# A Mamba audio tower on one core: convolution and silu two phases ahead, three table loads per phase, and jobs spread over all sixteen steps

## The chip, the cores and the metric

The kernel runs on one core of a Trainium2 chip. The metric is the device time of one execution in microseconds (us). All engines of the core are used: TensorE (PE in the profile), VectorE (DVE), ScalarE (ACT), GpSimd (POOL) and the DMA queue of SyncE (SP).

## What is computed

Input `x` is 64 sequences of 750 frames of 64 features. Three frames are spliced to one token, so that there are 64 x 250 tokens of 192 features, projected to 128. Then a bidirectional Mamba block and a normalised residual follow (the third part of the reference, the small network, adds its result to columns 128 to 143 of a tensor that has 128, so that what it returns is its normalised input, and the kernel adds just that):

```python
h = tok_ref(x, weight, bias)                       # [64, 250, 128]
h = h + attn_ref(layernorm(h), ...)                # both directions
h = h + ffn_ref(layernorm(h), W, b)
# one direction of attn_ref
xi, z = split(einsum('bld,ed->ble', x, in_proj))   # 256 + 256
xc = silu(causal_conv(xi, 4 taps) + conv_b)
dt, Bm, Cm = split(einsum('ble,fe->blf', xc, x_proj), [8, 24])
delta = softplus(einsum('blr,er->ble', dt, dt_w) + dt_b)
def step(h, inp):                                  # 16 states per channel
    h = exp(dt_[..., None] * A) * h + dt_[..., None] * bt[:, None, :] * xt[..., None]
    return h, einsum('bdn,bn->bd', h, ct)
y = (scan(step) + xc * Dv) * silu(z)
return einsum('ble,de->bld', y, out_proj)
```

## The kernel before

**Tiling.** The 64 sequences are worked in 32 chunks of two (500 tokens). Each chunk has two phases, d = 0 forward and d = 1 backward, so there are 64 phases. I call a phase of d = 0 even and one of d = 1 odd. Within a phase there are 16 steps k, one for each unit n: a unit is a pair of states r (8 pairs, r = k // 2) for one half db of the 256 channels (db = k % 2), 128 partitions by 2 x 500 elements.

**One unit passes four engines.** ScalarE makes the decays `da` of the unit (`decay`, two exps). TensorE fills a `g_ps` buffer (two of them) with the second input of the recurrence (`fill_g`). VectorE runs the scan (`scan`, L972) into the ring `hc` of five. GpSimd multiplies the result by C (`times_c`, L873). TensorE adds the product up, transposed, in `y_ps` (`add_up`, LAG = 3 steps later). The pair decides how `g_ps` is filled. *Direct*: two bf16 matmuls spread B over the partitions (L496, L497), and VectorE multiplies by `u` = delta * xc (`times_b`, L959). *Turned*: ScalarE scales the transposed u by B in eight activations per pair (`make_w`, L672) and TensorE transposes it back. *Diagonal*: TensorE multiplies the transposed u with a matrix that carries B on its diagonal and is brought in by DMA (L491).

**The front of the next phase and the tail of the last chunk** are jobs put between the units: convolution (`conv`, four parts of two matmuls), gate projection (`gates`), `xproj`, delta projection (`dt_proj`), transposes of B and u (`turn_b`, `turn_u`), the way back of y (`y_back`), output projection (`out_proj`), token projection (`tokens`) and the layer norms. Each PSUM job uses one of two banks, `m_ps`, and waits until the job that had the bank before has been read (`drained`).

**The order is written out by hand.** Each engine has its own in-order queue, and the constants at the file's top say at which step k (or at which (d, k)) a job stands in it. ScalarE's functions need tables: silu has one, softplus one and exp one. `load_set` puts a load in the queue, and a first silu brings one of its own.

Of the kernel before, what the change touches and what calls it, by code (L numbers as in the profile page):

```python
# [5 lines left out]
F32 = mybir.dt.float32  # L6
# [18 lines left out]
RING = 5  # L25
# [3 lines left out]
XR = 3 * 2 * NS + RANK  # L29
DT0 = 3 * 2 * NS  # L30
BANK = 512
# [4 lines left out]
DA_AHEAD = 3  # L36
LAG = 3
# [3 lines left out]
CONV, GATES, XPROJ, DT, SOFTPLUS, BT, Y0, Y1, U0, U1, UT0, UT1, PARTS, GATED0, GATED1 = 0, 4, 5, 6, 7, 6, 8, 9, 9, 10, 12, 13, 7, 10, 11  # L41
YT = (2, 3)
# [12 lines left out]
DIAG = 5  # L55
DIAG_DONE = 2 * DIAG + 2
DIAG_LOAD = 13
READY = TURNED + [DIAG]


def w_ops(table, m, k):

    found = []
    for r in sorted(table):
        for phase, at in ((m, k), (m + 1, k - UNITS)):
            done = 0
            for step, count in table[r]:
                if step == at and phase < PHASES:
                    found += [(phase, r, n) for n in range(done, done + count)]
                done += count  # L70
    return found


def w_before(table):

    found = []
    for r in sorted(table):
        done = 0
        for step, count in table[r]:
            if step < 0:  # L80
                found += [(0, r, n) for n in range(done, done + count)]
            done += count
    return found
# [18 lines left out]
def front_jobs(m):  # L102
    return [(CONV + 1, ("conv", m, 0)), (CONV + 3, ("conv", m, 1)), (GATES, ("gate", m, 0)), (GATES, ("gate", m, 1)),
            (XPROJ, ("xproj", m, 0)), (BT, ("bt", m, 0)), (DT, ("dt", m, 0)), (DT, ("dt", m, 1))]


def all_jobs():


    jobs = [("tokens", 0, 0), ("turn", 0, 0)] + [j for _, j in front_jobs(0)]  # L110
    jobs += [("ut", 0, 0), ("ut", 0, 1), ("tokens", 1, 0)]
    for m in range(PHASES):
        i, d = divmod(m, 2)
        steps = front_jobs(m + 1) if m + 1 < PHASES else []
        steps += [(Y0, ("y", m - 1, 0)), (Y1, ("y", m - 1, 1))] if m > 0 else []
        steps += [(UT0, ("ut", m + 1, 0)), (UT1, ("ut", m + 1, 1))] if m + 1 < PHASES else []
        steps += [(TURN[1], ("turn", i + 1, 0))] if TURN[0] == d and i + 1 < NCH else []
        steps += [(TAIL0[1], ("tail", i - 1, 0))] if TAIL0[0] == d and i > 0 else []
        steps += [(TAIL1[1], ("tail", i - 1, 1))] if TAIL1[0] == d and i > 0 else []
        steps += [(TOKENS[1], ("tokens", i + 2, 0))] if TOKENS[0] == d and i + 2 < NCH else []  # L120
        jobs += [j for _, j in sorted(steps, key=lambda s: s[0])]
# [6 lines left out]
def bank_of(*j):  # L128
    return JOB[j] % 2
# [6 lines left out]
def drained_at(*j):  # L136
    return JOB[j] // 2 + 1


def audio_tower_kernel(nc, x_t, tok_w, tok_b, dirs, ln_g, ln_b, eye, eye3, minus_eye, out):  # L140


    with ExitStack() as ctx:
# [28 lines left out]
        zt = sb("zt", [128, SC, TW])  # L172
# [28 lines left out]
        diag = sb("diag", [TP, 2, NT, TP])  # L201
        diag_rows = nc.dram_tensor("diag_rows", (TP, 2 * NT * TP), F32, kind="Internal").ap()
# [7 lines left out]
        loaded = sem("loaded")  # L210
# [6 lines left out]
        diag_written = sem("diag_written")  # L217
        diag_ready = sem("diag_ready")
# [31 lines left out]
        loads = []  # L250
        for d, (in_w, conv_w, conv_b, xproj_w, dt_w, dt_b, a_log, d_skip, out_w) in enumerate(dirs):
            loads += [(xiw[d], in_w[:, 0:DI]), (inw[d][:], in_w[:, DI:2 * DI]), (cwb[:, d], conv_w.partition_broadcast(128)), (convb[:, d], conv_b),
                      (xpw[:, d], xproj_w), (dtw[DT0:XR, d], dt_w), (dtb[:, d], dt_b), (a_neg[:, d], a_log),
                      (dskip[:, d], d_skip), (outw[:, d], out_w)]
        loads += [(eyes[:], eye3), (lng[:], ln_g.partition_broadcast(TP)), (lnb[:], ln_b.partition_broadcast(TP))]
        LOADED = 16 * len(loads)
        SETUP_DVE = 1 + RING + 1 + 1 + 2 * TAPS + 1 + 4
# [21 lines left out]
        def _(sp):  # L279
# [3 lines left out]
            for dst, src in loads:  # L283
                sp.dma_start(dst, src).then_inc(loaded, 16)
# [9 lines left out]
            def write_c(m):  # L294
# [33 lines left out]
            sp.wait_ge(setup_dve, 2 + RING)  # L328
            sp.dma_start(diag_rows, da[RING - 1][0:TP, :]).then_inc(diag_zeroed, 16)
            fetch(1)  # L330
            write_c(0)
            sp.wait_ge(diag_zeroed, 16)
            write_diag(0)
            fetch(2)
            sp.wait_ge(setup_dve, SETUP_DVE)
            for pair in range(CRING):
                spread_c(pair)
            load_diag(0)
            for m in range(PHASES):
                i, d = divmod(m, 2)  # L340
                for k in range(UNITS):
                    if i > 0 and (d, k) == STORE:
                        store(i - 1)
                    if k == XPROJ + 1 and m + 1 < PHASES:
                        write_c(m + 1)
                        write_diag(m + 1)
                    if k == DIAG_LOAD and m + 1 < PHASES:
                        load_diag(m + 1)
# [3 lines left out]
                    if (d, k) == TOKENS and i + 3 < NCH:  # L352
# [6 lines left out]
        def _(pe):  # L359
            def bank(*j):  # L360

                if JOB[j] >= 2:
# [30 lines left out]
            def conv(p, db, part):  # L393
# [5 lines left out]
                for k in range(2 * part, 2 * part + 2):  # L399
                    moving = zt[:, :, k:k + T] if d == 0 else zt[:, :, TW - 1 - k:TW - 1 - k - T:-1]  # L400
# [5 lines left out]
            def gates(p, db):  # L406
                d = p % 2
                m = bank("gate", p, db)
                moving = zt[:, :, PAD:PAD + T] if d == 0 else zt[:, :, PAD + T - 1:PAD - 1:-1]
# [11 lines left out]
            def dt_proj(p, db):  # L421
                wait_drained(pe, "xproj", p, 0)
                m = bank("dt", p, db)
                pe.matmul(m[:, 0:TC], dtw[DT0:XR, p % 2, db * 128:(db + 1) * 128], dbl[p % 2][DT0:XR, :],  # L424
# [42 lines left out]
            def fill_g(n):  # L467
# [46 lines left out]
            pe.wait_ge(setup_dve, 1)  # L514
            tokens(0)
            turn(0)
            pe.wait_ge(loaded, LOADED)
            pe.wait_ge(setup_dve, SETUP_DVE)
            for db in range(2):
                conv(0, db, 0)  # L520
                conv(0, db, 1)
            gates(0, 0)
            gates(0, 1)
            xproj(0)
            turn_b(0)
            dt_proj(0, 0)
            dt_proj(0, 1)
            turn_u(0, 0)
            turn_u(0, 1)
# [548 lines left out]
```

## Time and profile before

| what | value |
|---|---|
| runs | 3249.82, 3254.74 (median), 3255.82 us |
| the profiled execution | 3250.37 us |
| span of its instructions | 3248.6 us |
| PE, ACT, POOL, DVE busy | 94%, 92%, 91%, 88% of the span |
| granted TensorE clock, mean | 0.976 |

Busy time of PE is the union of overlapping matmuls; what one group of matmuls occupies is better taken from the starts of two that follow each other. The same holds for ScalarE, where an activation starts before the record of the last has ended. The profiled execution lies 4.4 us under the median of the three runs.

### The profile page before, as it was taken

To read this page: it belongs to the slowest core of one execution; us is meant where nothing else is said; L and a number is where in the kernel's file an instruction comes from. 1 tells how busy PE (TensorE), PEld (TensorE's weight loads), DVE (VectorE), ACT (ScalarE), POOL (GpSimd) and SP (SyncE) were. 2 spreads that over 40 slices of the span, in tenths; PEclk is the share of its full clock that TensorE was granted. 3 is DMA by queue.
4 is the path that set the end of the run, shared out by engine and by line. 5 is a ranking of instruction groups with operands and counts; after the bars stand their busy time and mean duration, and the time that the engine had idled before them with its cause. 6 is when DMAs were issued, how large, how long until landed. Compare 5 with 4: busy or idle time off the path is not lost. (4 is left out here: it accounts for less than half of the span.)

```text
span 3248.6 us, 56993 instructions
## 1 busy us (share of the span) xinstructions
PE 3060.4 (94%) x20096; PEld 2407.0 (74%) x20096; DVE 2870.2 (88%) x2325; ACT 3004.0 (92%) x5633; POOL 2948.0 (91%) x1829
## 2 busy tenths in 40 slices
PE   6999999999999999999999999999999999999995
PEld 3777777777777777777777777777777777777774
DVE  4989899889899899898898998998988989988985
ACT  5999999999999999999999999999999999999994
POOL 3899999999999999999999999999999999999996
PEclk9999999999999999999999999999999999999997
DMA  3333333333333333333333333333333333333331
GB/s 95 108 94 105 105 102 94 101 99 104 109 93 104 96 104 104 104 97 103 95 101 110 96 101 95 104 104 108 95 103 96 101 107 100 102 91 103 105 100 45
DMA packets 175186, 323.53 MB, mean 100 GB/s; under 512 B 76209, under 2 KB 100988, under 8 KB 174905
## 3 DMA queue, kind: packets, MB, share of 16 engines
q1 hardware_dynamic: 174904, 319.88, 33.1%
q8 instruction: 164, 2.69, 0.3%
q14 instruction: 118, 0.96, 0.1%
HBM read 308.84 MB, written 11.00 MB: 98 GB/s over the span
## 5 line engine op out<-in xcount | busy, mean ns | idle before, releaser
L873 POOL TENSOR_TENSOR hc<-hc,c_all 128x1000 f32<-128x1000 f32 x1024 | 2348.4, 2314 | 210.0 <-DVE hc L972 199.1
L972 DVE TENSOR_TENSOR_SCAN hc<-da,g_ps 128x1000 f32<-128x1000 f32 x1024 | 2250.3, 2227 | 250.8 <-PE g_ps L491 120.0
L728 ACT ACTIVATE da<-delta,a_neg 128x498 f32<-128x498 f32 x2048 | 1330.7, 698 | 5.4 <-DVE hc L972 4.6
L368 PEld LDWEIGHTS y_ps<-ident,hc 128*125 128x125 f32 x8192 | 1032.8, 192 | 310.9 <-issue 183.6
L368 PE MATMUL y_ps<-ident,hc 128*125 128x128 f32 x8192 | 1109.2, 280 | 65.5 <-POOL hc L873 64.9
L672 ACT ACTIVATE w<-ut,bt 125x256 f32<-125x256 f32 x2048 | 891.7, 496 | 0.5
L368 PE MATMUL g_ps<-ident,w 125*128 125x125 f32 x4096 | 561.2, 282 | 55.1 <-DVE hc L972 33.6
L368 PEld LDWEIGHTS g_ps<-ident,w 125*128 125x128 f32 x4096 | 471.0, 146 | 79.2 <-DVE hc L972 48.6
L959 DVE TENSOR_TENSOR g_ps<-u,g_ps 128x1000 f32<-128x1000 f32 x384 | 455.4, 1186 | 44.3 <-PE g_ps L497 43.8
L401 PE MATMUL m_ps<-zt,convw 128*128 128x500 f32 x1024 | 473.6, 584 | 0.9 <-ACT zt L606 0.9
L401 PEld LDWEIGHTS m_ps<-zt,convw 128*128 128x128 f32 x1024 | 189.2, 190 | 152.2 <-issue 122.2
L491 PE MATMUL g_ps<-diag,ut 125*128 125x125 f32 x2048 | 249.3, 275 | 0.0
L713 ACT ACT_TABLE_LOAD x191 | 245.1, 1283 | 3.4
L491 PEld LDWEIGHTS g_ps<-diag,ut 125*128 125x128 f32 x2048 | 238.8, 192 | 0.0
L850 POOL TENSOR_TENSOR u<-delta,xc 128x500 f32<-128x500 f32 x128 | 159.9, 1250 | 19.7 <-ACT delta L643 19.7
L496 PE MATMUL g_ps<-dbl,pick 96*128 96x500 bf16 x384 | 149.4, 389 | 6.3 <-DVE hc L972 6.2
L497 PE MATMUL g_ps<-dbl,pick 96*128 96x500 bf16 x384 | 147.3, 384 | 0.0
L624 ACT ACTIVATE gate<-m_ps 128x500 f32<-128x500 f32 x128 | 75.2, 588 | 73.7 <-PE m_ps L410 73.7
L424 PE MATMUL m_ps<-dbl,dtw 8*128 8x500 f32 x256 | 132.3, 622 | 0.2 <-ACT bt L651 0.2
L463 PEld LDWEIGHTS m_ps<-outw,yg 128*125 128x125 f32 x1024 | 119.0, 187 | 17.0 <-ACT ut L659 10.9
L463 PE MATMUL m_ps<-outw,yg 128*125 128x128 f32 x1024 | 124.3, 275 | 7.0 <-ACT ut L659 6.0
L410 PE MATMUL m_ps<-zt,inw 128*128 128x500 f32 x256 | 122.7, 599 | 7.1 <-ACT xc L617 7.1
(60 smaller groups left out, 2348.3 us busy)
## 6 DMA issues: line engine op xcount, KB each, us to landing
c_all<-c_rows SPq DMA_DIRECT2D x512, 500.0 KB, 3.8
diag<-diag_rows SPq DMA_DIRECT2D x64, 488.3 KB
xin<-x_t SPq DMA_DIRECT2D x32, 375.0 KB, 7.5
out<-out_sb SPq DMA_DIRECT2D x32, 250.0 KB
diag_rows<-dbl SPq DMA_DIRECT2D x128, 2.0 KB
c_rows<-dbl SPq DMA_DIRECT2D x64, 31.2 KB, 1.6
c_all<-f_conv_w SPq DMA_DIRECT2D x1, 512.0 KB
c_all<-b_conv_w SPq DMA_DIRECT2D x1, 512.0 KB
```

What stands on the lines that cost most here:

```text
L368: return pe.matmul(dst, src, ident[0:rows, 0:rows], start=first, stop=last, is_transpose=True, skip_group_check=True)
L401: mm = pe.matmul(columns(m), convw[d][:, k, db * 128:(db + 1) * 128], moving, start=k == 0, stop=k == TAPS - 1)
L463: mm = pe.matmul(m[0:TP, j * DM:(j + 1) * DM], yg[n // 2][:, n % 2, at:at + TP], outw[:, n // 2, n % 2, :], start=n == 0, stop=n == 3)
L491: mm = pe.matmul(g[:, at:at + TP], ut[p % 2][:, j, db * 128:(db + 1) * 128], diag[:, e, j, :], start=True, stop=True, skip_group_check=True)
L496: pe.matmul(g[:, LEAD:BANK], pick[:, 2 * r, :], upper(dbl[p % 2][0:K2, :]), start=True, stop=True)
L672: op = act.activation(w[w_index(p, r) % WRING][:, e, j, :], ut[p % 2][:, j, :], ACT.Copy, scale=bt[p % 2][:, j, 2 * r + e:2 * r + e + 1])
L713: act.add_instruction(mybir.InstLoadActFuncSet(name=nc.get_next_instruction_name(), act_func_set_id=which, ins=[], outs=[]))
L728: op = act.activation(states(da[n % RING])[j].rearrange("p (s t) -> p s t", s=SC)[:, :, 1:T], steps, ACT.Exp, scale=a_neg[:, p % 2, db, 2 ...
L850: pool.tensor_tensor(u[p % 2][:, db, :], delta[p % 2][:, db, :], xc[p % 3][:, db, :], ALU.mult).then_inc(u_ready, 1)
L873: pool.tensor_tensor(hc, hc, c_all[:, pair % CRING].rearrange("p n t -> p (n t)"), ALU.mult).then_inc(hc_ready, 1)
L959: dve.tensor_tensor(g, u[p % 2][:, db, :].unsqueeze(1).broadcast_to([128, 2, TC]), g, ALU.mult).then_inc(dbx_ready, 1)
L972: dve.tensor_tensor_scan(h[n % HRING][:], da[n % RING][:], across(g_ps[n % 2]), 0.0, ALU.mult, ALU.add).then_inc(scanned, 1)
```

## The change

The work is the same but for two things: ScalarE has three table loads per phase for four, and half of the delta projection reads 32 rows for 8. All else is order, buffers and waits.

- Convolution and silu of phase m + 2 are made in phase m (before: of phase m + 1). `zt`, the transposed tokens, gets two buffers, and tokens and their norm are made a chunk earlier.
- Both silus, the gates and both softplus stand in one window at step 9, with scalings between them. No decay is made at step 10; that of unit 13 is made ahead of the window, the next after it. The ring `da` has six buffers for five.
- Evictions by ScalarE mostly stand a step after the matmuls that fill the bank (`DBL`, `ZT`, `OUT0`, `OUT1`, `H0`, `UT1_COPY`).
- The pairs are direct 0, 2, 4, diagonal 1, turned 3, 5, 6, 7 (before: direct 0, 1, 3, diagonal 5, turned 2, 4, 6, 7). So each kind has as many pairs as before.
- The bank of a job is fixed by its kind (`BANK_OF`), not by its number.
- Set-up waits for the weights of each direction apart, and the first phase starts ahead of the second direction's weights. On the DMA queue the writes of B and C move from step 6 to step 2, the diagonal's load from step 13 to step 7.

```diff
-RING = 5
+RING = 6
-CONV, GATES, XPROJ, DT, SOFTPLUS, BT, Y0, Y1, U0, U1, UT0, UT1, PARTS, GATED0, GATED1 = 0, 4, 5, 6, 7, 6, 8, 9, 9, 10, 12, 13, 7, 10, 11
+XPROJ, CONV, WINDOW, BT, Y0, Y1, UT0, UT1 = 0, (4, 6, 7, 8), 9, 11, 3, 5, 14, 15
+DBL, YT, BT_COPY, UT0_COPY, UT1_COPY = 1, (2, 3), 12, 15, 0
+PARTS, U0, U1, GATED0, GATED1 = 7, 11, 12, 4, 6
-TURN, TAIL0, TAIL1, TOKENS = (0, 11), (0, 13), (0, 15), (1, 15)
-STATS_Z, POW_Z, NORM_Z = (0, 1), (0, 3), (0, 7)
-ADD_Z, STATS_Q, POW_Q, NORM_Q = (1, 6), (1, 7), (1, 8), (1, 9)
-RESIDUAL, STATS_OUT, POW_OUT, NORM_OUT, STORE = (1, 10), (1, 12), (1, 13), (1, 15), (1, 15)
+TURN, TAIL0, TAIL1, TOKENS = (0, 2), (0, 11), (0, 13), (1, 10)
+ZT, OUT0, OUT1, H0 = (0, 3), (0, 12), (0, 14), (1, 11)
+STATS_Z, POW_Z, NORM_Z = (1, 12), (1, 13), (1, 15)
+ADD_Z, STATS_Q, POW_Q, NORM_Q = (0, 15), (1, 1), (1, 2), (1, 4)
+RESIDUAL, STATS_OUT, POW_OUT, NORM_OUT, STORE = (1, 6), (1, 9), (1, 10), (1, 13), (1, 13)
+BANK_OF = {"tokens": (1, 1), "turn": (1, 1), "conv": (1, 0), "gate": (1, 0), "xproj": (0, 0), "dt": (1, 0), "bt": (1, 1),
+           "y": (0, 0), "ut": (0, 1), "tail": (0, 1)}
-W_ACT = {2: [(-2, 4), (-1, 4)], 4: [(0, 2), (1, 2), (2, 2), (3, 2)], 6: [(6, 3), (7, 2), (8, 3)], 7: [(9, 3), (10, 3), (11, 2)]}
+W_ACT = {3: [(0, 2), (1, 3), (2, 3)], 5: [(3, 2), (4, 3), (5, 3)], 6: [(5, 1), (6, 4), (7, 3)], 7: [(8, 3), (9, 5)]}
-DIAG = 5
-DIAG_LOAD = 13
+DIAG = {1: 7}
...
# ScalarE, in the loop over steps
-                    if n + DA_AHEAD < TOTAL:
+                    if k != WINDOW + 1 and DA_FIRST <= n + DA_AHEAD < TOTAL:
                         decay(n + DA_AHEAD)
+                    if k == WINDOW and n + DA_AHEAD + 1 < TOTAL:
+                        decay(n + DA_AHEAD + 1)
...
-                        if k == GATES:
-                            silus(m + 1)
+                    if k == WINDOW:
+                        scalings = w_ops(W_ACT, m, k)
+                        if m + 2 < PHASES:
+                            silus(m + 2)
+                        for op in scalings[:3]:
+                            make_w(*op)
+                        if front:
                             gates(m + 1, 0)
                             gates(m + 1, 1)
-                            load_set(EXP_SET)
...
+                        for op in scalings[3:]:
+                            make_w(*op)
+                        if front:
                             load_set(SOFTPLUS_SET)
                             softplus(m + 1, 0)
                             softplus(m + 1, 1)
                             load_set(EXP_SET)
# TensorE, in the loop over steps
+                    if m + 2 < PHASES and k in CONV:
+                        conv(m + 2, CONV.index(k) // 2, CONV.index(k) % 2)
+                    if front and k == WINDOW:
+                        gates(m + 1, 0)
+                        gates(m + 1, 1)
+                        dt_proj(m + 1, 0)
+                        dt_proj(m + 1, 1)
```

**The window on ScalarE.** Before, a steady even phase has its first silu at step 4 and its softplus at step 7. `xc` is the silu of the convolution, `delta` the softplus:

```order
L617 ACT_TABLE_LOAD
L617 ACTIVATE xc<-m_ps,convb 128x500 x2
L624 ACTIVATE gate<-m_ps 128x500 x2
L713 ACT_TABLE_LOAD
L728 ACTIVATE da<-delta,a_neg 128x2x249 x2
L636 ACTIVATE dbl<-m_ps 104x500
L728 ACTIVATE da<-delta,a_neg 128x2x249 x2
L651 ACTIVATE bt<-m_ps 125x64
L672 ACTIVATE w<-ut,bt 125x256 x3
L728 ACTIVATE da<-delta,a_neg 128x2x249 x2
L713 ACT_TABLE_LOAD
L643 ACTIVATE delta<-m_ps,dtb 128x500 x2
```

Now, steps 9 to 12 of an even phase:

```order
L748 ACTIVATE da<-delta,a_neg 128x2x249 x4
L634 ACT_TABLE_LOAD
L634 ACTIVATE xc<-m_ps,convb 128x500 x2
L690 ACTIVATE w<-ut,bt 125x256 x3
L641 ACTIVATE gate<-m_ps 128x500 x2
L690 ACTIVATE w<-ut,bt 125x256 x2
L731 ACT_TABLE_LOAD
L661 ACTIVATE delta<-m_ps,dtb 128x500 x2
L731 ACT_TABLE_LOAD
```

The two groups of silu and softplus have become one, without the exp table between them and without a decay between them.

**TensorE at the same place,** steps 4 to 6 of an even phase before, with buffer numbers (`inw` is the gate projection, `dtw` that of delta):

```order
L368 MATMUL g_ps1<-ident,w2 128x125 x8
L410 MATMUL m_ps1<-zt,inw1 128x500
L410 MATMUL m_ps0<-zt,inw1 128x500
L368 MATMUL y_ps1<-ident,hc3 125x128 x8
L496 MATMUL g_ps0<-dbl0,pick 128x500
L497 MATMUL g_ps0<-dbl0,pick 128x500
L417 MATMUL m_ps1<-xc0,xpw 104x500 x2
L368 MATMUL y_ps0<-ident,hc4 125x128 x8
L496 MATMUL g_ps1<-dbl0,pick 128x500
L497 MATMUL g_ps1<-dbl0,pick 128x500
L432 MATMUL m_ps0<-ident,dbl1 125x16 x4
L424 MATMUL m_ps1<-dbl1,dtw 128x500
```

Now, from the fill of unit 10 at step 9 to that of unit 12:

```order
L379 MATMUL g_ps0<-ident,w0 128x125 x8
L423 MATMUL m_ps1<-zt1,inw1 128x500
L423 MATMUL m_ps0<-zt1,inw1 128x500
L438 MATMUL m_ps1<-dbl1,dtw 128x500
L438 MATMUL m_ps0<-dbl1,dtw 128x500
L379 MATMUL y_ps0<-ident,hc3 125x128 x8
L379 MATMUL g_ps1<-ident,w0 128x125 x8
L379 MATMUL y_ps1<-ident,hc4 125x128 x8
```

Gates and delta projection, in the same two banks, stand now ahead of one `add_up` (`y_ps`) and of the fill of unit 11. Before, two fills of `g_ps` and two `add_up` lay between the two projections.

**The norm of the next tokens.** Before, ScalarE has it (`z`) in the even phase, behind the softplus:

```order
L713 ACT_TABLE_LOAD
L599 ACTIVATE z<-h,shift,rstd 125x128 x4
L672 ACTIVATE w<-ut,bt 125x256 x2
L728 ACTIVATE da<-delta,a_neg 128x2x249 x2
```

Now it stands at step 15 of the odd phase, ahead of the next phase's decays, transposed u and scalings:

```order
L725 ACTIVATE out_sb<-s,shift,gain 125x128 x4
L748 ACTIVATE da<-delta,a_neg 128x2x249 x4
L677 ACTIVATE ut<-m_ps 125x4x128
L616 ACTIVATE z<-h,shift,rstd 125x128 x4
L748 ACTIVATE da<-delta,a_neg 128x2x249 x2
L677 ACTIVATE ut<-m_ps 125x4x128
L690 ACTIVATE w<-ut,bt 125x256 x2
```

and GpSimd makes its `shift` at step 13 of the odd phase, behind the residual, the power of the output norm, two `u` and the units before it:

```order
L905 TENSOR_TENSOR hc<-hc,c_all 128x1000
L853 TENSOR_SCALAR minus_mean<-meanvar 125x4
L854 TENSOR_SCALAR vareps<-meanvar 125x4
L856 TENSOR_TENSOR rstd<-vareps,half 125x4
L860 TENSOR_TENSOR shift<-minus_mean,rstd 125x4
L905 TENSOR_TENSOR hc<-hc,c_all 128x1000 x10
```

Before, it stood at step 3 of the even phase, behind six `times_c` and no job of another kind.

## Rows read from the trace of the kernel before

**Rows 1.** Page of the profile, part 1: busy time, share of the span, instructions.

```profile
PE 3060.4 (94%) x20096; PEld 2407.0 (74%) x20096; DVE 2870.2 (88%) x2325; ACT 3004.0 (92%) x5633; POOL 2948.0 (91%) x1829
```

**Rows 2.** Windows: stretch, length, busy of PE, PEld, DVE, ACT, POOL, granted clock, DMA.

```profile
229.20:3100.94 2871.74, 2758.33 (x18199) 2171.14 (x18198) 2590.11 (x2088) 2721.01 (x5105) 2668.05 (x1654) 0.98 0.34 101
...
1526.80:1531.30 4.50, 4.46 (x24) 4.25 (x25) 4.50 (x3) 4.50 (x11) 4.50 (x2) 0.62 0.28 86
```

**Rows 3.** Waits: who waited for whom: us in total, times, longest us.

```profile
DVE hc L972 <- PE g_ps L491: 120.0, 121, 1.5
ACT gate L624 <- PE m_ps L410: 73.7, 128, 1.6
...
POOL minus_mean L821 <- DMA lnb<-ln_b: 16.9, 1, 16.9
```

**Rows 4.** Timeline, ScalarE: start, us, instruction, [idle before it <-releaser].

```profile
1546.22 1.28 ACT L617 ACT_TABLE_LOAD   x1
1547.51 1.25 ACT L617 ACTIVATE xc<-m_ps,convb 128x500 f32<-128x500 f32 x2
1549.77 0.59 ACT L624 ACTIVATE gate<-m_ps 128x500 f32<-128x500 f32 x1 [1.02 <-PE m_ps L410]
...
1561.90 1.65 ACT L599 ACTIVATE z<-h,shift,rstd 125x128 f32<-125x128 f32 x4
1563.45 0.89 ACT L672 ACTIVATE w<-ut,bt 125x256 f32<-125x256 f32 x2
1564.25 1.30 ACT L728 ACTIVATE da<-delta,a_neg 128x498 f32<-128x498 f32 x2
```

**Rows 5.** Timeline, TensorE, a phase of even number (1549.0 to 1600.0 us).

```profile
1526.82 1.17 PE L368 MATMUL y_ps<-ident,hc 128*125 128x128 f32 x8 [2.48 <-POOL hc L873]
...
1551.23 0.39 PE L496 MATMUL g_ps<-dbl,pick 96*128 96x500 bf16 x1
...
1551.68 1.84 PE L417 MATMUL m_ps<-xc,xpw 128*104 128x500 f32 x4
1553.36 1.04 PE L368 MATMUL y_ps<-ident,hc 128*125 128x128 f32 x8
...
1562.48 1.95 PE L491 MATMUL g_ps<-diag,ut 125*128 125x125 f32 x16
1564.27 1.01 PE L447 MATMUL m_ps<-xc,skipw 128*128 128x500 f32 x2
...
1577.66 1.04 PE L368 MATMUL y_ps<-ident,hc 128*125 128x128 f32 x8
1578.53 1.02 PE L368 MATMUL g_ps<-ident,w 125*128 125x125 f32 x8
```

**Rows 6.** Timeline, VectorE.

```profile
1524.54 0.87 DVE L945 BATCH_NORM_STATS2 stats<-s 125x6 f32<-125x128 f32 x4 [2.51 <-POOL s L887]
...
1555.44 1.18 DVE L959 TENSOR_TENSOR g_ps<-u,g_ps 128x1000 f32<-128x1000 f32 x1
1556.75 6.52 DVE L972 TENSOR_TENSOR_SCAN hc<-da,g_ps 128x1000 f32<-128x1000 f32 x3
1563.19 0.65 DVE L985 TENSOR_TENSOR yg<-gate,m_ps 128x500 f32<-128x500 f32 x1
```

**Rows 7.** Timeline, GpSimd.

```profile
1519.31 1.26 POOL L850 TENSOR_TENSOR u<-delta,xc 128x500 f32<-128x500 f32 x1
1520.52 1.28 POOL L883 TENSOR_TENSOR s<-s,lng 125x512 f32<-125x512 f32 x1
...
1524.46 6.85 POOL L873 TENSOR_TENSOR hc<-hc,c_all 128x1000 f32<-128x1000 f32 x3
1531.40 0.24 POOL L821 TENSOR_SCALAR minus_mean<-meanvar 125x4 f32<-125x4 f32 x1
...
1533.49 13.69 POOL L873 TENSOR_TENSOR hc<-hc,c_all 128x1000 f32<-128x1000 f32 x6
...
1558.09 1.03 POOL L836 TENSOR_TENSOR dbl<-dbl 64x500 f32<-64x500 f32 x1
```

More of the change, by code:

```diff
@@ L71, in w_ops @@
     return found
[L74 to L83, printed above, removed]
 def w_index(m, r):
@@ L125, with bank_of @@
 JOB = {j: n for n, j in enumerate(all_jobs())}
-def bank_of(*j):
-    return JOB[j] % 2
+def bank_of(kind, m, part):
+    return BANK_OF[kind][part]
+ORDER = [[j for j in all_jobs() if bank_of(*j) == b] for b in range(2)]
+IN_BANK = {j: n for jobs in ORDER for n, j in enumerate(jobs)}
 def filled_at(*j):
@@ L171, in audio_tower_kernel @@
         z = [sb(f"z{j}", [TP, NT, DM]) for j in range(3)]
-        zt = sb("zt", [128, SC, TW])
+        zt = [sb(f"zt{j}", [128, SC, TW]) for j in range(2)]
         stats = sb("stats", [TP, 3, NT, 6])
@@ L209, in audio_tower_kernel @@
         tokens_loaded = sem("tokens_loaded")
-        loaded = sem("loaded")
+        loaded = [sem(f"loaded{d}") for d in range(2)]
         setup_dve = sem("setup_dve")
@@ L282, in _ @@
                 sp.dma_start(dst, src).then_inc(tokens_loaded, 16)
-            for dst, src in loads:
-                sp.dma_start(dst, src).then_inc(loaded, 16)
+            sp.wait_ge(setup_dve, 1)
+            for d in range(2):
+                for dst, src in loads[d]:
+                    sp.dma_start(dst, src).then_inc(loaded[d], 16)
             def fetch(c):
@@ L408, in gates @@
                 m = bank("gate", p, db)
[L409 removed]
+                rows = zt[p // 2 % 2]
+                moving = rows[:, :, PAD:PAD + T] if d == 0 else rows[:, :, PAD + T - 1:PAD - 1:-1]
                 pe.matmul(columns(m), inw[d][:, db * 128:(db + 1) * 128], moving,
@@ L521, in _ @@
                 conv(0, db, 1)
+            xproj(0)
+            dt_proj(0, 0)
+            dt_proj(0, 1)
+            tokens(1)
+            turn_b(0)
+            fill_g(0)
+            fill_g(1)
+            turn_u(0, 0)
+            turn_u(0, 1)
+            pe.wait_ge(loaded[1], LOADED[1])
+            pe.wait_ge(setup_dve, SETUP_W)
+            for db in range(2):
+                conv(1, db, 0)
+                conv(1, db, 1)
             gates(0, 0)
             gates(0, 1)
[L524 to L529, printed above, removed]
-            tokens(1)
-            fill_g(0)
             for m in range(PHASES):
@@ L746, in _ @@
             load_set(EXP_SET)
-            act.wait_ge(setup_dve, SETUP_DVE)
-            for n in range(DA_AHEAD):
-                decay(n)
+            act.wait_ge(setup_dve, SETUP_F)
+            decay(0)
+            decay(1)
+            decay(2)
+            tokens(1)
+            bt_copy(0)
+            act.wait_ge(loaded[1], LOADED[1])
+            act.activation(a_neg[:, 1], a_neg[:, 1], ACT.Exp).then_inc(setup_act, 1)
             ut_copy(0, 0)
             ut_copy(0, 1)
-            tokens(1)
-            for op in w_before(W_ACT):
-                make_w(*op)
+            decay(3)
+            decay(4)
+            norm_z(1)
+            silus(1)
+            gates(0, 0)
+            gates(0, 1)
+            load_set(EXP_SET)
             for m in range(PHASES):
@@ L890, in _ @@
             power(0, 0)
+            split_mid(0)
+            split_low(0)
             make_u(0, 0)
             make_u(0, 1)
-            split_mid(0)
-            split_low(0)
-            for op in w_before(W_POOL):
-                make_w(*op)
+            power(0, 1)
             for m in range(PHASES):
@@ L914, in _ @@
                         make_u(m + 1, 1)
-                    if i + 1 < NCH and (d, k) == POW_Z:
-                        power(0, i + 1)
+                    if i + 2 < NCH and (d, k) == POW_Z:
+                        power(0, i + 2)
                     if i > 0:
@@ L935, in _ @@
         def _(dve):
+            dve.memset(dtw[64:DT0, :, :], 0.0).then_inc(setup_dve, 1)
             dve.memset(xin[K2:K2 + 1, :, :], 1.0).then_inc(setup_dve, 1)
-            dve.memset(zt[:], 0.0).then_inc(setup_dve, 1)
+            for j in range(2):
+                dve.memset(zt[j][:], 0.0).then_inc(setup_dve, 1)
             for j in range(RING):
```

260 lines of the change are left out of this document (137 added, 123 removed).

## The prediction

> **What bounds the kernel now.** I read the page's busy times first. All four engines are within 6% of each other, and PE leads with 94% [rows 1]. So no engine has much to give, and what counts is the waits between them. Second, the long window: 29 whole chunks take 2871.74 us, 99.03 us each, and of these ScalarE is busy 93.8, GpSimd 92.0 and VectorE 89.3 [rows 2]. Every engine idles 5 us or more in a chunk. Third, the waits: VectorE waits 121 times for the diagonal's matmuls, about 1 us each, and ScalarE waits 73.7 us in all for the gates' matmuls, because it reads a bank in the step in which it is filled [rows 3]. Last, the timelines, for what each item occupies from its start to the next one's:
>
> - ScalarE [rows 4]: a table load 1.29, two silus 1.25 (softplus the same), a decay (two exps) 1.20, a scaling 0.40, the norm `z` 1.55. Copies of 500 elements count 0.48, by their likeness to a gate's 0.59 less the overlap.
> - TensorE [rows 5]: an `add_up` 0.87, a turned fill the same, a direct fill 0.45, a diagonal fill 1.79, a pair of f32 matmuls of 500 columns 1.68. A `y_back` is half of such a pair and half an `add_up`, 1.27; sixteen small matmuls (`out_proj`, `tokens`) count as a diagonal fill.
> - VectorE [rows 6]: a scan 2.15, a product by u 1.31 more, `yg` 0.6, a set of statistics 1.2.
> - GpSimd [rows 7]: `times_c` 2.28 (13.69 for six), `u` 1.21, the residual 3.94, a norm's power 2.1 with the gain and 1.9 without, a split 1.03.
>
> **The loads.** Before, a phase has four table loads, now three. Each of the 64 that go frees 1.29 us [rows 4]: 83 us of ScalarE's time. It has 93.8 busy us in a chunk and would have 91.2. The Trainium skill (ScalarE: Activation LUTs, What ACT_TABLE_LOAD costs) gives a load of about 1283 ns and a drain of about 1380 ns behind it, 2.66 us for each switch. By that, 170 us would go, an estimate; the trace agrees with the load (1.28 us) and shows the silu 1.29 us after the load's start, so with no drain that costs.
>
> **What stays the same.** Direct, diagonal and turned pairs are as many as before, so VectorE's, TensorE's and GpSimd's work is unchanged. GpSimd's 92.0 us per chunk, with 1 us between dependent small operations, is a floor of 93. The delta projection with 32 rows has the same 500 columns, and the eviction of 120 rows for 104 the same 500 elements. I count both at nothing. The bound is one activation more per chunk, 0.5 us.
>
> **The steps where the units wait.** I lay the new order out by these prices. A scan of unit n+1 needs its fill, the fill needs scan n-1, an `add_up` stands behind three units, and each queue is in order. Time 0 is the end of scan 1 of an odd phase.
>
> Odd phase. VectorE does statistics (1.2), units 2 and 3 (4.3), `yg` and the direct units 4 and 5 (7.5): scan 5 ends at 13.0. From there GpSimd has no gap: `times_c` of 5 to 15.4, residual to 19.3, then up to the norm's shift seven `times_c` (16.0), two splits (2.1), the output norm's power (2.1), two `u` (2.4) and the power (1.9), to 43.9. ScalarE has its window at 18.5 to 30.6 and comes to `z` at about 40.0. So it waits 3.9 us there. VectorE meanwhile reaches scan 10 at 28.2, waits 0.9 for fill 11 and 1.3 for fill 12 (behind `tokens`), and ends scan 15 at 42.4 and scan 1 of the even phase at 49.3.
>
> Even phase. After `z` (to 45.5) ScalarE has steps 0 to 8 without a gap: nine decays 10.8, 27 scalings 10.8, five copies 2.4, to 69.5. Then the window: two decays 2.5, load 1.3, silus 1.2, three scalings 1.2, first gate 0.6. Only then has TensorE a free bank for the delta projection: 76.3. Its pair (1.7), the `add_up` (0.9) and fill 11 (0.9, and 0.3 until VectorE starts) stand in one queue, so scan 11 starts at 80.1. VectorE had ended scan 10 at about 76.4. That is a wait of 3.7 us, with the units of all engines behind it. Then TensorE is the slowest: steps 10 to 15 take 1.7, 3.8, 1.7, 3.5, 2.2 and 1.8 (both halves of `out_proj` stand in this stretch) from 79.0, to 93.9, where VectorE alone needs 2.15 a step. Step 0 with `xproj` adds 3.0, and scan 1 ends at 100.0.
>
> So the chunk takes 100.0 for 99.03, and the loads' 2.6 us are lost to the window, in which TensorE can do no fill while ScalarE goes through 6.8 us of it. Put on the old order, the same rules give waits of 0.8 and 1.1 us at the two diagonal fills, where the trace has 0.99 in the mean [rows 3]; these waits go, since the diagonal stands behind two direct units now and VectorE gives it 3.46 us. The gates' waits (73.7 us) go too, but ScalarE gets new ones instead.
>
> Over 31 chunks that is +30 us.
>
> **The ends.** GpSimd sat 16.9 us at the start for the last weight to land [rows 3]. It no longer waits for it, and the first direction's weights are 16 loads for 23. But the second convolution and the gates of phase 0 stand ahead of the loop now, and unit 2 is behind them. I take 5 us, between 0 and 12. The last two phases have no silu: 2 us. The queue of the DMAs: writes at step 2 wait for the last `times_c` of the phase before, about 2 us, and the C rows behind them are needed four units later. Nothing, if GpSimd lags under 4 units; else 4 us a phase.
>
> **The sum** against the profiled execution: 3250.4 + 30 - 5 - 2 = 3273. The median of the three runs lies 4.4 higher, and I forecast on its scale: 3278.
>
> **Rivals.**
>
> 1. *The forecast*, chance 0.40: `z` waits for GpSimd and the even phase's window is late. 3260 to 3300.
>
> 2. *GpSimd is not behind* at step 13, because it starves less in the direct pairs than I think. Then `z` costs no wait, the window starts 1.9 us earlier, and 98.1 us per chunk give 31 x -0.9 - 7 = -35: 3220, faster. For it: the forecast's wait rests on a GpSimd that has no gap for 31 us. Against it: the trace has such stretches, six `times_c` in a row [rows 7]. It decides if scan 5 of the odd phase ends 2 us earlier. Chance 0.24.
>
> 3. *The saved load arrives in full*, as where ScalarE alone sets the pace: 83 us less, 3170; the floor of GpSimd, 31 x (93 - 99), would be -183 and is not reached with any wait. For it: ScalarE has the longest busy time beside PE and the fewest gaps. Against: in the new order it waits for others 9 us per chunk. Chance 0.12.
>
> 4. *TensorE's clock falls in the window*. Before, an idle time of 2.48 us stands ahead of a stretch of 4.5 us with a granted clock of 0.62 in the mean, so part of it at 1.2 GHz for 2.4 [rows 2, 5]. That cost 4.5 x 0.38 = 1.7 us. In the even window TensorE idles 1.4 and 0.8 us, with 1.7 us of gates between. If that lowers the clock as well, 31 x 1.7 = 53 us come on top: 3331. Chance 0.14. The Trainium skill (TensorE: Matmul & The Clock Gate, HAM oscillation) says that idle gaps between bursts can send the engine back to half rate in each turn of a loop, which speaks against a window that gathers what TensorE must wait for; the trace agrees for the one gap of 2.48 us and shows none for shorter ones.
>
> 5. *The gains and losses cancel*: 3255, chance 0.10.
>
> **The numbers.** Under 0.2%, 6.5 us, a measurement of this kernel can't tell a change. Slower by more: cases 1 and 4, 0.54. Within: case 5, 0.10. Faster: cases 2 and 3, 0.36. The range takes in case 2 with 10 us below it and case 4, and leaves out case 3 and a part of the edges: 3210 to 3333. Case 1 and 4 alone: 3260 to 3333.
>
> **What would show it.** Table loads 3 x 64 and ScalarE's busy time near 2920 us. A chunk of 100.0 us. ScalarE's `z` waiting about 4 us for `shift` in each chunk, VectorE's scan waiting over 3 us for a turned fill once in each even phase and about 1 us in each odd one, with no wait for the diagonal. TensorE waiting for `xc` at the gates. I am wrong if `z` doesn't wait (case 2), if ScalarE has hardly a wait (case 3), or if the stretch from step 10 to step 15 of the even phase is not TensorE's.

## The result, and the profile after

The changed kernel takes 3289.64 us (median of four runs, 3288.33 to 3289.95), the kernel before 3255.14 us beside it (3249.82 to 3255.82). The ratio is 1.0109, with a 95% interval of 1.0091 to 1.0126: slower by 1.1%. The profiled execution took 3289.76 us, with a span of 3288.0 against 3248.6. The forecast was 3278, slower.

The page's busy times of the changed kernel answer to [rows 1]:

```profile
PE 3045.5 (93%) x20096; PEld 2377.0 (72%) x20096; DVE 2865.9 (87%) x2329; ACT 2919.5 (89%) x5573; POOL 2951.0 (90%) x1829
```

ScalarE is busy 84.5 us less than before, and nobody gains by it. The trace has 195 table loads for 256, 61 less and not 64, since the set-up needs a few more; they make up 78.3 us of it. Where it went shows in one chunk, from a product by u to the same one a chunk later, as a window (stretch, length, busy of PE, PEld, DVE, ACT, POOL, granted clock, DMA), beside [rows 2]:

```profile
1514.76:1615.08 100.32, 94.51 (x629) 73.95 (x628) 89.12 (x73) 91.00 (x176) 92.24 (x58) 1.00 0.32 100
```

The chunk takes 100.32 us for 99.03. ScalarE idles 9.3 us in it. The granted clock is 1.00 all through, where before a part of each chunk ran at the lower level.

The waits of the changed kernel (us in total, times, longest), to be read against [rows 3]:

```profile
DVE hc L1005 <- PE g_ps L379: 263.2, 155, 3.7
...
ACT z L616 <- POOL shift L860: 101.1, 31, 4.5
...
DVE hc L1005 <- PE g_ps L505: 15.7, 31, 7.9
...
ACT gate L641 <- PE m_ps L423: 3.1, 8, 0.7
```

The waits that the change aimed at are gone: the diagonal's 120.0 us became 15.7 (7.9 of them once, at the start), the gates' 73.7 became 3.1. In their place stand VectorE's waits for turned fills, up to 3.7 us, and ScalarE's wait for the norm's `shift`, once in each of 31 chunks.

The first of the two new places is the norm `z` in an odd phase. ScalarE's timeline, and GpSimd's of the same time (start, us, instruction, [idle before it]):

```profile
1547.58 0.60 ACT L677 ACTIVATE ut<-m_ps 125x512 f32<-125x512 f32 x1 [1.07 <-PE m_ps L379]
1551.51 1.65 ACT L616 ACTIVATE z<-h,shift,rstd 125x128 f32<-125x128 f32 x4 [3.33 <-POOL shift L860]
```

```profile
1542.56 1.26 POOL L882 TENSOR_TENSOR u<-delta,xc 128x500 f32<-128x500 f32 x1
1543.78 2.32 POOL L905 TENSOR_TENSOR hc<-hc,c_all 128x1000 f32<-128x1000 f32 x1
1546.05 1.26 POOL L882 TENSOR_TENSOR u<-delta,xc 128x500 f32<-128x500 f32 x1
1547.26 2.32 POOL L905 TENSOR_TENSOR hc<-hc,c_all 128x1000 f32<-128x1000 f32 x1
...
1551.27 0.20 POOL L860 TENSOR_TENSOR shift<-minus_mean,rstd 125x4 f32<-125x4 f32 x1
```

GpSimd has no gap before `shift`, and ScalarE's queue stands for 3.33 us. The second place is the window of an even phase, on ScalarE, TensorE and VectorE:

```profile
1577.22 2.51 ACT L748 ACTIVATE da<-delta,a_neg 128x498 f32<-128x498 f32 x4
1579.75 1.28 ACT L634 ACT_TABLE_LOAD   x1
1581.04 1.25 ACT L634 ACTIVATE xc<-m_ps,convb 128x500 f32<-128x500 f32 x2
1582.18 1.30 ACT L690 ACTIVATE w<-ut,bt 125x256 f32<-125x256 f32 x3
1583.38 1.05 ACT L641 ACTIVATE gate<-m_ps 128x500 f32<-128x500 f32 x2
```

```profile
1581.77 1.96 PE L423 MATMUL m_ps<-zt,inw 128*128 128x500 f32 x4 [1.14 <-ACT xc L634]
1584.10 1.55 PE L438 MATMUL m_ps<-dbl,dtw 8*128 8x500 f32 x4 [0.37 <-ACT gate L641]
1585.58 1.14 PE L379 MATMUL y_ps<-ident,hc 128*125 128x128 f32 x8
1586.55 1.02 PE L379 MATMUL g_ps<-ident,w 125*128 125x125 f32 x8
```

```profile
1587.70 4.36 DVE L1005 TENSOR_TENSOR_SCAN hc<-da,g_ps 128x1000 f32<-128x1000 f32 x2 [3.71 <-PE g_ps L379]
1593.64 4.37 DVE L1005 TENSOR_TENSOR_SCAN hc<-da,g_ps 128x1000 f32<-128x1000 f32 x2 [1.57 <-PE g_ps L379]
1598.85 2.24 DVE L1005 TENSOR_TENSOR_SCAN hc<-da,g_ps 128x1000 f32<-128x1000 f32 x1 [0.84 <-PE g_ps L379]
```

Two decays, the load and the silus stand ahead of the gates' free bank; the gates' eviction ahead of the delta projection; and this ahead of fill 11, which scan 11 waits for.

### The profile page after: what moved, and what is told of

The parts are those of the page before. It is cut to its first block and busy times, and to the rows that moved or that the text cites. A ratio compares the mean times of both kernels' runs of the same rounds, so it can differ in the third digit from the quotient of the medians.

```text
span 3288.0 us, 56949 instructions
## 1 busy us (share of the span) xinstructions
PE 3045.5 (93%) x20096; PEld 2377.0 (72%) x20096; DVE 2865.9 (87%) x2329; ACT 2919.5 (89%) x5573; POOL 2951.0 (90%) x1829
## 5 line engine op out<-in xcount | busy, mean ns | idle before, releaser
L748 ACT ACTIVATE da<-delta,a_neg 128x498 f32<-128x498 f32 x2048 | 1317.5, 701 | 2.0 <-DVE hc L1005 1.2
L379 PEld LDWEIGHTS y_ps<-ident,hc 128*125 128x125 f32 x8192 | 997.4, 188 | 254.4 <-issue 169.7
L379 PE MATMUL y_ps<-ident,hc 128*125 128x128 f32 x8192 | 1083.0, 275 | 42.5 <-POOL hc L905 42.3
L379 PE MATMUL g_ps<-ident,w 125*128 125x125 f32 x4096 | 531.7, 272 | 63.9 <-DVE hc L1005 63.3
L379 PEld LDWEIGHTS g_ps<-ident,w 125*128 125x128 f32 x4096 | 449.0, 141 | 94.9 <-DVE hc L1005 94.9
L616 ACT ACTIVATE z<-h,shift,rstd 125x128 f32<-125x128 f32 x128 | 52.7, 482 | 101.1 <-POOL shift L860 101.1
L461 PE MATMUL m_ps<-xc,skipw 128*128 128x500 f32 x256 | 131.1, 594 | 0.8 <-DVE yg L1018 0.8
L677 ACT ACTIVATE ut<-m_ps 125x512 f32<-125x512 f32 x128 | 75.8, 592 | 56.1 <-PE m_ps L379 56.1
```

What stands on the lines that cost most here:

```text
L379: return pe.matmul(dst, src, ident[0:rows, 0:rows], start=first, stop=last, is_transpose=True, skip_group_check=True)
L748: op = act.activation(states(da[n % RING])[j].rearrange("p (s t) -> p s t", s=SC)[:, :, 1:T], steps, ACT.Exp, scale=a_neg[:, p % 2, db, 2 ...
```

## Experiments

All were timed in three rounds beside the kernel before, and each ratio is to it. It took 3248.6 to 3253.1 us there (medians) and 3255.1 beside the changed kernel, which was not timed again, so times of different groups are compared with 6 us to spare. Lengths of phases and chunks below are means over the steady part of a trace, from the end of one scan 1 to the next.

**e1: the norm `z` later.** The norm of a chunk's tokens is made behind the `dbl` copy of the next chunk's step 1 instead of at step 15 of the odd phase.

```diff
-STATS_Z, POW_Z, NORM_Z = (1, 12), (1, 13), (1, 15)
+STATS_Z, POW_Z, Z_LATE = (1, 12), (1, 13), (0, 1)
-                    if i + 2 < NCH and (d, k) == NORM_Z:
-                        norm_z(i + 2)
+                    if 0 < i and i + 1 < NCH and (d, k) == Z_LATE:   # behind xproj(m + 1)
+                        norm_z(i + 1)
```

> The changed kernel with the norm z on ScalarE moved from step 15 of the odd phase to step 1 of the next even phase, behind the copy of dbl. If the wait of z for GpSimd's shift holds up ScalarE until the window of the even phase (my theory), the 3 us wait goes, the window starts about 1.7 us earlier, VectorE's wait for the fill of unit 11 falls from 3.7 to about 2 us, and the time from 3289.6 to about 3235 us (31 x 1.7 = 53 us less). If TensorE's work behind the window or GpSimd sets the pace whatever ScalarE does (rival), the time stays within 8 us of 3289.6.

**e2: the delta projection behind fill 11.**

```diff
                         gates(m + 1, 0)
                         gates(m + 1, 1)
+                    if front and k == WINDOW + 1:
                         dt_proj(m + 1, 0)
                         dt_proj(m + 1, 1)
```

> The changed kernel with the delta projection on TensorE behind the add_up of step 9 and the fill of unit 11, no longer ahead of them. My theory: VectorE's scan of unit 11 then waits 1.4 us for 3.7 in the even phase and none in the odd one, but TensorE has the same work behind it and is the slowest engine there, so only its idle time in the window is won back: 0.8 us in the even and 0.5 us in the odd phase, 31 x 1.3 = 40 us less, 3250 us. Rival, that the fill's place in the queue is the whole loss: 3.7 + 1.1 us per chunk, 31 x 4.8 = 149 us less, 3141 us. Rival, that the softplus now comes later and takes it all back: 3290 us.

**e3: both.**

> Both of these moves together. My theory: TensorE starts what is behind the window 2.2 us earlier in the even phase and 0.5 us in the odd one, 31 x 2.7 = 84 us less: 3205 us, and faster than the kernel before the change (3255 us). If the two waits are one and the same (rival), it is no better than the better one of the two moves alone.

Measured: e1 3248.27 us (0.9988, 0.9979 to 0.9997), e2 3260.75 (1.0029, 1.0018 to 1.0041), e3 3238.36 (0.9958, 0.9942 to 0.9975). Each place alone gives back 41 and 29 us, both together 51. So these two places hold the whole loss against before, and some more. That is the mechanism of the forecast; the amounts fell short in all three (53, 40 and 84 us were expected). In e1 the even window's silus start 2.0 us earlier, the second gate only 1.4, as it now waits for its matmul, and VectorE's wait for fill 11 goes from 3.7 to 2.3 us.

In e3 the even phase gets 2.4 us shorter (50.88 to 48.52), as expected. The shortfall is in the odd phase, which gets longer (49.42 to 50.18) where 0.5 us should have gone. One part of it is a wait that e2 has too, on TensorE and then VectorE:

```profile
1510.27 1.11 PE L438 MATMUL m_ps<-dbl,dtw 8*128 8x500 f32 x4
1512.29 2.77 PE L389 MATMUL m_ps<-tokw,xin 96*125 96x128 f32 x16 [0.91 <-ACT delta L662]
1514.85 1.91 PE L379 MATMUL y_ps<-ident,hc 128*125 128x128 f32 x8
1516.56 1.11 PE L379 MATMUL g_ps<-ident,w 125*128 125x125 f32 x8
```

```profile
1517.81 2.24 DVE L1006 TENSOR_TENSOR_SCAN hc<-da,g_ps 128x1000 f32<-128x1000 f32 x1 [4.23 <-PE g_ps L379]
```

The projection now stands right ahead of the tokens, which take its bank and wait for its eviction. The other part is TensorE's clock. A chunk later the wait of 0.91 us is the same, but the matmuls behind it are faster and VectorE waits less:

```profile
1611.90 2.00 PE L389 MATMUL m_ps<-tokw,xin 96*125 96x128 f32 x16 [0.91 <-ACT delta L662]
```

```profile
1615.76 2.24 DVE L1006 TENSOR_TENSOR_SCAN hc<-da,g_ps 128x1000 f32<-128x1000 f32 x1 [2.58 <-PE g_ps L379]
```

The two stretches as windows (columns as above) show the granted clock, 0.62 and 1.00:

```profile
1512.29:1516.76 4.47, 4.47 (x25) 4.47 (x26) 1.29 (x1) 4.44 (x7) 4.15 (x7) 0.62 0.38 115
1611.90:1615.47 3.57, 3.57 (x32) 3.49 (x32) 1.28 (x1) 3.54 (x6) 3.25 (x6) 1.00 0.26 89
```

Of 27 steady odd phases of e3, the 12 in which the clock falls take 51.2 us in the mean, the other 15 take 49.5. So the wait takes back the 0.5 us that the move frees there, and the clock the rest.

**e4, e5, e6: what a table load costs by where it stands.** Each has one more load of the exp table per phase and computes the same. e4 puts it at step 11, behind the window; e5 into the window, right ahead of the silus' load; e6 into the kernel before, at step 8, behind softplus and a decay.

```diff
+                    if k == WINDOW + 2:         # e4
+                        load_set(EXP_SET)
+                        load_set(EXP_SET)       # e5
                         if m + 2 < PHASES:
                             silus(m + 2)
+                    if k == SOFTPLUS + 1:       # e6, in the kernel before
+                        load_set(EXP_SET)
```

> The changed kernel with one more exp table load per phase, behind the window, after the decay of step 11: 64 x 1.29 = 83 us more work for ScalarE, four loads per phase as before the change. My theory: ScalarE waits there for others anyway (for the output projection, the transposed u, and z), so nothing to 8 us more, 3290 to 3298 us. If ScalarE's busy time sets the pace (rival): 83 us more, 3373 us.

> The changed kernel with one more exp table load per phase, in the window ahead of the first silu. My theory: the load lies on the path from ScalarE's decays over silu and gate to TensorE's delta projection and the fill of unit 11, so it costs its full 1.29 us in each of 64 phases: 83 us more, 3372 us. If the window is not on the path (rival), it costs no more than the same load behind the window, under 8 us.

> The kernel before the change with one more exp table load per phase, after the decay of step 8, so five for four. ScalarE is busy 93.8 of 99.03 us in a chunk there. My theory: the old order is mostly paced by ScalarE, so that a load costs more than half of its 83 us, 45 to 83 us more (3300 to 3338 us). Rival, that the old order has room for a load on ScalarE as the new one has: under 10 us more (3255 to 3265 us), and then taking a load away could not have brought anything either.

Measured: e4 3289.56 us (1.0117, 1.0102 to 1.0132), the changed kernel's time to 0.1 us, with 85.5 us more of ScalarE busy. e5 3327.05 (1.0236, 1.0221 to 1.0251): 37 us more than the changed kernel, about half of the loads' 83. e6 3355.27 (1.0323, 1.0308 to 1.0339): 107 us more than the kernel before on that chip, 1.3 times the loads. So a load is worth nothing, half or more than itself by its place. In e5 one load of two is paid. `z` stands between the odd phase's window and the even one's. The load in the odd window goes into the wait that `z` has anyway, and `z` starts 43.8 us behind scan 1 of the odd phase in both kernels. The load in the even window comes behind it, and the chunk takes 101.58 us for 100.32, one load more. No run has the load in one window alone. The waits of e5:

```profile
DVE hc L1006 <- PE g_ps L379: 308.2, 156, 4.3
...
ACT z L616 <- POOL shift L861: 64.1, 31, 4.2
```

`z` waits 37 us less than in the changed kernel (1.2 us in each of 31 chunks), VectorE for turned fills 45 us more. In e6 ScalarE is late with the scalings of a turned pair, and behind such a wait TensorE's clock falls:

```profile
PE g_ps L368 <- ACT w L672: 121.5, 62, 2.9
```

```profile
1522.90 1.54 PE L368 MATMUL g_ps<-ident,w 125*128 125x125 f32 x8 [2.01 <-ACT w L672]
1524.23 1.06 PE L368 MATMUL m_ps<-ident,u 128*125 128x128 f32 x4
1525.09 2.71 PE L463 MATMUL m_ps<-outw,yg 128*125 128x128 f32 x16
```

Sixteen small matmuls take 2.71 us there, where the changed kernel has 1.91, and the granted clock is 0.67 from 1522.90 to 1528.00. Its mean over the run is 0.948 for 0.976. Whether some of the 24 us over the loads' own time lies there was not separated.

**e7: the new mix of pairs in the old order.** The kernel before, with diagonal 1 and turned 3, 5, 6, 7, and the convolutions left where they were.

```diff
-W_ACT = {2: [(-2, 4), (-1, 4)], 4: [(0, 2), (1, 2), (2, 2), (3, 2)], 6: ...
+W_ACT = {3: [(-2, 4), (-1, 4)], 5: [(0, 2), (1, 2), (2, 2), (3, 2)], 6: ...
-DIAG = 5
+DIAG = 1
```

> The kernel before the change with the pairs of the new one alone: direct 0, 2, 4, diagonal 1, turned 3, 5, 6, 7, with the scalings at the steps they had. My theory: the waits for the diagonal's matmuls at steps 9 and 10 (120 us in all) go, but at steps 1 and 2 the diagonal fills meet the convolution, TensorE has 4.3 us of work in each for VectorE's 3.5 and 2.15, and a wait of about as much comes there: within 25 us of 3255 us. Rival, that the mix itself is worth its 120 us: 3135 us.

Measured: 3413.76 us (1.0504, 1.0487 to 1.0522), 165 more: both theories missed. The waits:

```profile
DVE hc L972 <- PE g_ps L368: 188.1, 155, 2.1
ACT yts L682 <- PE y_ps L368: 171.9, 125, 4.9
...
DVE g_ps L959 <- PE g_ps L497: 132.2, 105, 28.5
```

The diagonal's fills (1.79 us each) now share steps 1 and 2 with the convolution's pairs. The direct fills behind them come late, and so do the eviction of y and what stands behind it in ScalarE's queue. Further on, VectorE waits for the fills of units 6 and 7, now turned, beside the gates and `xproj` (0.90 and 1.17 us in one phase). How the 165 us divide between these places no run separates, nor does one have the new order with the old mix. My price for the mix as a part by itself, nothing within 25 us, was wrong.

**e8, e9: more jobs moved.** e8 is e3 with the tokens a step later; e9 also has the second half of the output projection, and the norms behind it, 2 to 4 steps later.

```diff
-TURN, TAIL0, TAIL1, TOKENS = (0, 2), (0, 11), (0, 13), (1, 10)
+TURN, TAIL0, TAIL1, TOKENS = (0, 2), (0, 11), (0, 13), (1, 11)       # e8
+TURN, TAIL0, TAIL1, TOKENS = (0, 2), (0, 11), (1, 1), (1, 11)        # e9
```

(e8: `H0`, `STATS_Z`, `POW_Z` a step later too. e9: `OUT1` (1, 2) to `NORM_OUT` (1, 15).)

> Both moves (norm z at step 1, delta projection behind the fill of unit 11) and the token projection of the odd phase a step later (step 11, its eviction 12, the statistics 13, the power 14). With the two moves alone the trace shows TensorE 0.91 us idle at the token projection, until the first softplus has read the bank, and a stretch at the lower clock behind it; VectorE waits 4.2 us for the fill of unit 12, which stands behind the projection. My theory: this wait is the reason that the two moves together won 51 us for the 84 I had worked out, and without it some 2 to 3 us per chunk go, 31 x 2.5 = 78 us: 3160 us, between 3145 and 3190. Rival, that TensorE's work between window and step 0 is the bound in the odd phase too: no change, 3238 us.

> The kernel e8 with the second half of the output projection moved from step 13 of the even phase to step 1 of the next odd phase, and what hangs on it (eviction 2, add of z 3, statistics 4, power 5, norm 7, residual 9, statistics 12, power 13, output 15). My theory: from the window to step 0 of the even phase TensorE has 3.4 us more work than VectorE; half of this goes to a step at which VectorE has 3.47 us and a set of statistics, so 1.7 us per chunk go, 31 x 1.7 = 53 us less than e8. Rival: GpSimd, whose 93 us per chunk are near by now, or its later norm powers take it back, and the time is that of e8 within 10 us.

Measured: e8 3292.56 us (1.0129, 1.0114 to 1.0145), e9 3333.0 (1.0255, 1.0238 to 1.0272). e8 missed its 3160 by 132 us; e9 was expected 53 us under e8 and came 40 over it. TensorE in e8:

```profile
1540.37 1.93 PE L389 MATMUL m_ps<-tokw,xin 96*125 96x128 f32 x16
1544.39 0.57 PE L446 MATMUL m_ps<-ident,dbl 16*125 16x16 f32 x4 [2.10 <-ACT h L609]
1544.90 1.14 PE L379 MATMUL y_ps<-ident,hc 128*125 128x128 f32 x8
1545.88 1.80 PE L379 MATMUL g_ps<-ident,w 125*128 125x125 f32 x8
```

The tokens no longer wait for the delta eviction, but the transposes of B right behind them use the same bank and wait for the tokens' own, which in ScalarE's queue stands behind a table load and two decays (four exps). An `add_up` and a turned fill wait behind. In e9 the output norm comes too late instead:

```profile
1573.20 1.65 ACT L726 ACTIVATE out_sb<-s,shift,gain 125x128 f32<-125x128 f32 x4 [4.21 <-POOL shift L861]
```

**e10, e12: the same, without the bank's conflict.** e10 is e8 with the tokens in the other bank. e12 is e3 with the tokens at step 12, behind the transposes, in their old bank.

```diff
-BANK_OF = {"tokens": (1, 1), "turn": (1, 1), ...
+BANK_OF = {"tokens": (0, 0), "turn": (1, 1), ...                     # e10
-TURN, TAIL0, TAIL1, TOKENS = (0, 2), (0, 11), (0, 13), (1, 10)
+TURN, TAIL0, TAIL1, TOKENS = (0, 2), (0, 11), (0, 13), (1, 12)       # e12
```

> The kernel with z late, the delta projection behind fill 11 and the tokens at step 11, with one number changed: the tokens' matmuls go to the other bank, so that the transposes of B and C behind them no longer wait for the tokens' eviction. My theory: the 2.10 us idle of TensorE in each chunk is that wait and nothing else, so 31 x 2.1 = 65 us go from 3292.6, which gives 3228, and no matmul of the transposes of B waits for ScalarE's h any more. The rival: ScalarE itself is late there, since h stands behind four decays, and the transposes' own eviction or the fills wait as before; then the time stays within 15 us of 3292.

> The kernel with z late and the delta projection behind fill 11, with the tokens at step 12, behind the transposes of B and C, and their eviction, statistics and power two steps later. The bank of the tokens has then been read long before. My theory: of the odd phase's 4.23 us in which VectorE waits for fill 12, the delta eviction's 0.91, the tokens' own 1.8 and the slow clock go (2.9 us), and about 1 comes back at fill 14, so 31 x 1.9 = 59 us go from 3238.4: 3180, between 3150 and 3215. The rival: the wait of VectorE only moves to the fill behind step 12, and the time stays within 15 us of 3238; or the norm z, one step nearer now, is waited for by the next phase's transposes, and it is slower.

Measured: e10 3206.92 us (0.9869, 0.9853 to 0.9886), e12 3265.47 (1.0045, 1.003 to 1.006). One number took 86 us from e8, more than the 65 of the wait itself. The clock behind the wait accounts for about the rest: in e8, 23 of 27 steady odd phases have a stretch at the lower level and take 52.2 us in the mean, the other four 51.0; e10 has none there, and its odd phase takes 48.9 (mean clock of the run 0.981 and 0.992). A chunk of e10, between two scans behind the tokens:

```profile
1504.03:1601.66 97.63, 93.19 (x630) 73.91 (x630) 89.11 (x73) 91.23 (x176) 92.09 (x58) 1.00 0.34 103
```

It is the fastest version of this study: 1.3% under the kernel before, 2.5% under the changed one. In e12 the conflict was only turned round, so that the tokens wait for the transposes' eviction, and `z` waits again, since its power is two steps later:

```profile
1528.98 2.00 PE L389 MATMUL m_ps<-tokw,xin 96*125 96x128 f32 x16 [1.03 <-ACT bt L670]
```

```profile
1543.89 1.65 ACT L617 ACTIVATE z<-h,shift,rstd 125x128 f32<-125x128 f32 x4 [2.43 <-POOL shift L861]
```

## Why the prediction came out as it did

The direction and the mechanism held, and the time of 3289.64 lies 12 us above the forecast, inside the range. Against the profiled executions it is 16 us (3289.8 for 3273). The 4.4 us that the forecast added for the median's scale have no counterpart in the changed kernel, whose profiled execution lies at its median; that they hide a part of the miss is luck. By its steps:

- *The loads free 83 us of ScalarE*: 84.5 measured, its busy time 2919.5 for "near 2920". The agreement is closer than its reason: 61 loads with 78.3 us went, for 64, and the decays, which overlap more now, are busy 13 us less (1317.5 for 1330.7). The step that the saving doesn't reach the end held too, and e4 shows it directly: 64 loads put back at another place cost nothing.
- *Odd phase.* `z` waits 3.9 us: 3.33 measured here, 101.1 / 31 = 3.3 in the mean. VectorE waits 0.9 and 1.3 for fills 11 and 12: 1.11 and 1.28. From scan 1 to scan 1 49.3: 49.4 (statistics at 1507.63, end of scan 1 at 1557.0).
- *Even phase.* Scan 11 waits 3.7 us: 3.71. Behind it TensorE leads, as forecast, with VectorE waiting 1.57 and 0.84. Its 50.7 came out as 50.9. At its end the layout is off in who leads: the TensorE steps add up to 93.7 and not 93.9, and step 0 is given to `xproj`, while VectorE goes without a wait from scan 15 (1598.85) to the end of scan 1 (1607.94). So a chunk is 0.3 us longer than forecast: 1.29 us over before, for 1.0. From the first product of the second phase to the end of the last scan (98.40 to 3251.06 after, 99.52 to 3210.78 before) that is +41.4 us where the sum has +30. This is the larger of the mis-sized terms, 11 us; the ends make 5 more.
- *The ends.* The first product by u starts at 41.28 us for 52.51, 11 us earlier. 8 us of this are there at the first `z` (14.21 for 22.06), ahead of which GpSimd no longer waits for the last weight; the gates, now behind the first fills, are some of the rest. But 7.90 us of it are lost at once:

```profile
58.22 4.37 DVE L1005 TENSOR_TENSOR_SCAN hc<-da,g_ps 128x1000 f32<-128x1000 f32 x2 [7.90 <-PE g_ps L505]
```

  This is the second convolution and the gates ahead of the loop, with unit 2 behind. What is left at the second phase is 1.1 us, not 5. The end gives 0.9, not 2. The sum is -1.1 + 41.4 - 0.9 = 39.4, the difference of the spans; the forecast's was 23.
- *The diagonal's and the gates' waits go*: yes. But e7 shows that the pairs' mix could not be counted alone; the forecast took it together with the convolution's new steps, and no run parts the two.
- *Rival 2, no wait for `z`*: it was priced at 1.9 us a chunk, 3220. e1 takes that wait away by moving `z`: 41 us, 1.3 a chunk, 3248, no change against the kernel before. The window does start as much earlier as the rival says (2.0 us), but its second gate then waits for TensorE.
- *Rival 3, the saved load arrives in full*: e4 and e5 rule it out for this order. In the kernel before a load at step 8 does cost its time and more (e6), which is why the saving looked sure.
- *Rival 4, the clock falls in the window*: it did not. TensorE idles 1.14 and 0.37 us there (forecast 1.4 and 0.8), and the granted clock is 1.00 over the chunk. The falls of the kernel before are gone: mean 0.993 for 0.976. But the prediction read these falls wrongly, from one chunk. A gap of about 2.5 us, as in [rows 5], stands ahead of a fall in 5 chunks only. In 25 others TensorE had no idle time over 0.2 us in the 9 us before; what stood there were matmuls of few rows, the transposes of B and the delta projection:

```profile
1603.48 0.47 PE L432 MATMUL m_ps<-ident,dbl 16*125 16x16 f32 x3
1603.89 1.54 PE L424 MATMUL m_ps<-dbl,dtw 8*128 8x500 f32 x3
1605.36 1.21 PE L368 MATMUL y_ps<-ident,hc 128*125 128x128 f32 x8
1606.36 1.87 PE L368 MATMUL g_ps<-ident,w 125*128 125x125 f32 x8
```

  Nor is 1.7 us what such a stretch costs there: runs of the kernel before with a mean clock of 0.992 took 3248.03 and 3248.39 us, runs with 0.976 3247.92 and 3248.71. The two gaps of the window did not set off what the Trainium skill (TensorE: Matmul & The Clock Gate, HAM oscillation) warns of, an engine back at half rate behind an idle gap in each turn of a loop; the gap of e6, 2.01 us, did.

What stays open: why the chunk is 0.3 us longer than the laid-out one, which no run separates from the errors of its prices. The kernel before with one load less, the direct test of what the saving was worth in the old order, was not run; e6 tests only one more.

## What to carry to other kernels

Time taken off an engine in a set of in-order queues is worth what the wait behind it lets through: put the same instruction back at two or three places and time that, before you rebuild an order to save it. When jobs move, list for each bank who had it before and where in its reader's queue that eviction stands; one bank number was worth 86 us here, more than the whole change. And price a change of order together: parts that each look neutral (the pairs' mix, e7) can cost 165 us alone.

## What the runs showed of the hardware

- A table load took 1.28 us, and the function behind it started 1.29 us after the load did, also where two loads follow each other (1596.61, 1597.90, then the silu at 1599.19 in e5). Its worth in the kernel's time went from 0 (e4) over 0.6 us (e5) to 1.7 us each (e6).
- TensorE's granted clock fell from the higher of its two levels (2.4 GHz) to the lower (1.2 GHz) behind idle gaps of 2.48 us (kernel before), 2.10 (e8), 2.01 (e6) and 0.91 (e3), and in 25 chunks of the kernel before behind no gap at all. So a gap does not decide it alone. In e3 the 0.91 us stand ahead of the token projection in 30 chunks, with the same matmuls around them, and the clock fell there in 12. In the changed kernel the gaps of 1.14 and 0.37 us in the window left it at 1.00 in every steady chunk. In the kernel before and in e3 the delta projection, whose matmuls have 8 rows (half of them 32 in e3), stands shortly ahead of the fall. That matmuls of few rows favour it is a guess; no run separates them.
- What such a stretch costs depends on whether TensorE is waited for there: 1.7 us in an odd phase of e3, 1.2 in one of e8, nothing that shows in the kernel before.
